# Dense experts: the gate multiplied into the hidden layer on VectorE, and all experts summed in one PSUM bank

### What does this kernel compute?

```python
x2 = _layernorm(src, ln2_g, ln2_b)
sel = jax.nn.sigmoid(x2 @ sel_w)                     # 32 experts
scores, idx = jax.lax.top_k(sel, K)                  # K = 4
gate = (jax.nn.one_hot(idx, E, dtype=sel.dtype) * scores[..., None]).sum(-2)
h = jax.nn.relu(jnp.einsum('bsd,edh->bseh', x2, keys))
moe_out = jnp.einsum('bseh,ehd,bse->bsd', h, values, gate)
return src + moe_out
```

### What does the change do?

The gate is applied between the two expert matmuls. TensorE transposes the gate of the group (512 tokens x 32 experts) into the sum bank, ScalarE copies it to SBUF and sends it to DRAM, and SyncE loads one row of it for each expert, spread over all 128 partitions, into a ring of four buffers. VectorE computes max(key product, 0) times that row out of PSUM in one 512-wide operation; ScalarE's relu is gone. TensorE adds the value products of all 32 experts in one PSUM bank, and VectorE adds that bank to `acc` once for each group. The experts begin 6 turns later in a pass (`HOLD`) and then come in three turns out of four. SyncE's loads of the second layer and GpSimd's norms are woven in turns too. The last group has two banks for the key product and one for the sum.

```diff
+SPREAD = 4
+HOLD = 6
...
+        gateT = tab[0:E1].rearrange("p t w -> p (t w)")[:, 0:GW]
...
+        spread = sb("spread", [P, SPREAD, GW])
...
+        gate_rows = nc.dram_tensor("gate_rows", [E1, GW], F32, kind="Internal").ap()
...
-        MOE_BANKS = (6,), (7,)
-        LAST_BANKS = (6, 0), (7, 1)
+        MOE_BANKS = (6,)
+        LAST_BANKS = (6, 0)
+        SUM_BANK = 7
...
-        def pe_moe(pe, g, hidden, output):
+        def pe_moe(pe, g, hidden):
 
             n = len(hidden)
 
-            pe.wait_ge(F1("sexp"), g * 2 + 2)
+            pe.wait_ge(F1("gate_ready"), g * 2 + 2)
+            pe.wait_ge(F1("sum_done"), g + 1)
+            for t in range(GT):
+                last = nc.tensor.transpose(PS[0:E1, SUM_BANK, t * P:(t + 1) * P], gate[:, t, :], ident)
+            last.then_inc(F1("gateT_mm"), 1)
+            for _ in range(HOLD):
+                yield
             for e in range(E1 + 1):
                 if e < E1:
-
+                    if not e:
+                        pe.wait_ge(F1("gateT_ready"), g + 1)
                     pe.wait_ge(F1("he_ready"), g * E1 + (e + 3 - n))
                     mm(bank(hidden[e % n]), keys[:, e, :], xT2[:], start=True, stop=True).then_inc(F1("he_mm"), 1)
                 if e:
                     pe.wait_ge(F1("he_ready"), g * E1 + (e + 2))
-
-                    pe.wait_ge(F1("acc_done"), g * E1 + (e + 2 - n))
                     for t in range(GT):
-                        last = mm(PS[:, output[(e - 1) % n], t * D:(t + 1) * D], he[:, (e - 1) % 2, t * P:(t + 1) * P],
-                                  values[:, e - 1, :], start=True, stop=True)
+                        last = mm(PS[:, SUM_BANK, t * D:(t + 1) * D], he[:, (e - 1) % 2, t * P:(t + 1) * P],
+                                  values[:, e - 1, :], start=(e == 1 and t == 0), stop=(e == E1 and t == GT - 1))
                     last.then_inc(F1("ye_mm"), 1)
                 yield
-                if e % 2:
+                if e % 3 == 1:
...
         def act_moe(a, g, hidden):
             n = len(hidden)
-            for e in range(E1 + 1):
-                if e < E1:
-                    a.wait_ge(F1("he_mm"), g * E1 + (e + 1))
-
-                    a.wait_ge(F1("ye_mm"), g * E1 + (e + 1))
-                    act(he[:, e % 2, :], bank(hidden[e % n]), ACT.Relu).then_inc(F1("he_ready"), 1)
+
+            a.wait_ge(F1("gateT_mm"), g + 1)
+            act(gateT, PS[0:E1, SUM_BANK, :], ACT.Copy).then_inc(F1("gateT_ready"), 1)
+            a.wait_ge(F1("gateT_ready"), g + 1)
+            a.dma_start(gate_rows, gateT).then_inc(F1("gate_out"), 16)
+            for _ in range(HOLD + E1 + 13):
                 yield
-                if e % 2:
-                    yield
-            yield
 
             a.wait_ge(sem("fin_ready"), g * 2 + 2)
             a.dma_start(out_v[:, bass.ds(g * GT, GT), :], acc[:]).then_inc(sem("out_done"), 16)
...
-        def dve_moe(d, ch, g, output):
-            n = len(output)
-
-            d.wait_ge(F1("gate_ready"), g * 2 + 2)
+        def dve_moe(d, ch, g, hidden):
+
+            n = len(hidden)
+
+            for _ in range(HOLD):
+                yield
             for e in range(E1 + 1):
-                if e:
-                    d.wait_ge(F1("ye_mm"), g * E1 + (e + 2))
-
-                    d.wait_ge(F1("acc_done"), g * E1 + (e + 1))
-                    for t in range(GT):
-                        last = V.scalar_tensor_tensor(acc[:, t, :], PS[:, output[(e - 1) % n], t * D:(t + 1) * D],
-                                                      gate[:, t, e - 1:e], acc[:, t, :], ALU.mult, ALU.add)
-                    last.then_inc(F1("acc_done"), 1)
+                if e < E1:
+                    d.wait_ge(F1("he_mm"), g * E1 + (e + 1))
+                    d.wait_ge(sem(f"spread_in{e % SPREAD}"), 16 * (E1 // SPREAD) * g + 16 * (e // SPREAD + 1))
+
+                    d.wait_ge(F1("ye_mm"), g * E1 + (e + 1))
+                    V.scalar_tensor_tensor(he[:, e % 2, :], bank(hidden[e % n]), 0.0, spread[:, e % SPREAD, :], ALU.max, ALU.mult)\
+                     .then_inc(F1("he_ready"), 1)
                 yield
-                if e % 2:
+                if e % 3 == 1:
                     yield
-            need_apart(d, F1("acc_done"), g * E1 + (E1 + 2))
+            d.wait_ge(F1("ye_mm"), g * E1 + (E1 + 2))
+            V.tensor_tensor(acc[:], PS[:, SUM_BANK, :].rearrange("p (t d) -> p t d", t=GT), acc[:], ALU.add).then_inc(F1("sum_done"), 1)
+            need_apart(d, F1("sum_done"), g + 2)
...
+            def sp_moe(g):
+
+                sp.wait_ge(F1("gate_out"), 16 * (g + 1))
+                for _ in range(HOLD - 3):
+                    yield
+                for e in range(E1 + 1):
+                    if e < E1:
+                        if g * E1 + e >= SPREAD:
+                            sp.wait_ge(F1("he_ready"), g * E1 + e + 3 - SPREAD)
+                        sp.dma_start(spread[:, e % SPREAD, :], gate_rows[e].partition_broadcast(P))\
+                          .then_inc(sem(f"spread_in{e % SPREAD}"), 16)
+                    yield
+                    if e % 3 == 1:
+                        yield
+
+            def sp_second(g, s):
+                if not s:
+                    sp.wait_ge(sem("y_used"), 2 * g + 2)
+                own_k = slice(ST * s * TOP0, ST * (s + 1) * TOP0)
+                sp.dma_start(yrows[:, own_k, :], made_v[:, (g * GT + ST * s) * TOP0:(g * GT + ST * (s + 1)) * TOP0, :])\
+                  .then_inc(sem(f"y_in{s}"), 16)
+                if s:
+                    sp.wait_ge(R1("v_ready"), g * 8 + 4 * GROUPS)
+                    context(g)
+                for _ in range(2):
+                    yield
+                if s and not g:
                     sp.wait_ge(sem("y_used"), 4)
                     sp.dma_start(keys, io["keys"]).then_inc(sem("kv_in"), 16)
                     sp.dma_start(values, io["values"]).then_inc(sem("kv_in"), 16)
-
+                for _ in range(18):
+                    yield
                 for t in range(ST):
-                    for s in range(STREAMS):
-                        i = ST * s + t
-                        tile(sp, sem("bd_ev_a"), g, t, s, per=2)
-                        tile(sp, sem("bd_ev_v"), g, t, s, per=2)
-                        sp.dma_start(relbuf[i], bds[s].rearrange("p r h -> p (r h)")).then_inc(sem(f"bd_out{s}"), 16)
-                    for s in range(STREAMS):
-                        i = ST * s + t
-                        sp.wait_ge(sem(f"bd_out{s}"), g * 32 + 16 * (t + 1))
-                        for j in range(2):
-                            shifted = bass.AP(relbuf_t, i * P * REL * H + j * SEQ * REL * H + (SEQ - 1) * H,
-                                              [[REL * H - H, SEQ], [1, SEQ * H]])
-                            sp.dma_start(skew[64 * j:64 * j + 64, i, :, :].rearrange("p j h -> p (j h)"), shifted)\
-                              .then_inc(sem(f"bd_in{i}"), 16)
+                    i = ST * s + t
+                    tile(sp, sem("bd_ev_a"), g, t, s, per=2)
+                    tile(sp, sem("bd_ev_v"), g, t, s, per=2)
+                    sp.dma_start(relbuf[i], bds[s].rearrange("p r h -> p (r h)")).then_inc(sem(f"bd_out{s}"), 16)
+                    yield "step"
+                    sp.wait_ge(sem(f"bd_out{s}"), g * 32 + 16 * (t + 1))
+                    for j in range(2):
+                        shifted = bass.AP(relbuf_t, i * P * REL * H + j * SEQ * REL * H + (SEQ - 1) * H,
+                                          [[REL * H - H, SEQ], [1, SEQ * H]])
+                        sp.dma_start(skew[64 * j:64 * j + 64, i, :, :].rearrange("p j h -> p (j h)"), shifted)\
+                          .then_inc(sem(f"bd_in{i}"), 16)
+                    yield
+                for _ in range(7):
+                    yield
+
+            for g in range(GROUPS):
+                alternate(lambda s: sp_second(g, s), sp_moe(g - 1) if g else None)
+            run_all(sp_moe(GROUPS - 1))
...
+            def pool_second(s):
+                for turn in range(30):
+                    if turn in (0, 5, 15, 27):
+                        for _ in range(2 if turn == 15 else 1):
+                            yield "step"
+                            answer()
+                    if turn < 29:
+                        yield
+
+            def pool_moe(g):
+                for _ in range(HOLD - 3):
+                    yield
+                for e in range(E1):
+                    yield
+                    if e % 3 == 1:
+                        yield
+                for _ in range(4):
+                    yield
+                for _ in range(STREAMS):
+                    answer()
+
             for g in range(GROUPS):
-                for i in range(LN_SECOND):
-                    norm(n + i)
-                n += LN_SECOND
-                if g:
-                    for i in range(LN_MOE):
-                        norm(n + i)
```

(46 more changed lines are left out.)

### Where does the old version spend its time?

The page is one execution under the profiler, slowest core; times in us unless marked ns, Lnnn a source line. Parts: engine busy times, 40 slices in busy tenths (PEclk is TensorE's granted clock), DMA queues, the critical chain, the costliest instruction groups (busy, mean ns, idle before and its releaser), DMA issues.

```text
span 1087.5 us, 16710 instructions
## 1 busy us (share of the span) xinstructions
PE 809.4 (74%) x5848; PEld 535.5 (49%) x5892; DVE 622.6 (57%) x1896; ACT 373.3 (34%) x722; POOL 169.0 (16%) x196
## 2 busy tenths in 40 slices
PE   4877787877477476785786985679687678697897
PEld 3554554545166244253554554456435455444575
DVE  5565555655022355646566586656577657568566
ACT  2524333252024052521253632244442126353232
POOL 0027063260736201001001001000101000100100
PEclk9999999999789698966898995699897589899699
DMA  9401010000374500530000260000081000032000
GB/s 332 170 23 30 0 39 1 20 1 0 107 230 115 203 31 2 207 102 0 1 2 1 97 212 11 1 0 2 1 268 50 2 1 1 1 138 94 10 1 11
DMA packets 43167, 68.50 MB, mean 63 GB/s; under 512 B 24348, under 2 KB 33306, under 8 KB 41947
## 3 DMA queue, kind: packets, MB, share of 16 engines
q1 hardware_dynamic: 35355, 65.79, 18.5%
q0 software_dynamic: 5632, 0.77, 0.5%
q10 hardware_dynamic: 2112, 1.05, 0.3%
HBM read 39.56 MB, written 39.26 MB: 72 GB/s over the span
## 4 chain that ended last, share of the span: by engine, by line
PE 53%; DVE 26%; issue 8%; ACT 5%; POOL 4%; DMA 3%; DVEq 0%; SPq 0%; POOLq 0%; ACTq 0%
PE PS L550 10%; PE PS L544 9%; PE PS L527 7%; DVE mx L930 4%; DVE work L931 4%; PE PS L425 3%; DVE acc L1063 3%; PE PS L410 3%; DVE work L928 3%; PE PS L419 2%; PE PS L390 2%; POOL rstd L1241 2%; PE PS L319 2%; PE PS L370 2%; ACT work L669 2%
## 5 line engine op out<-in xcount | busy, mean ns | idle before, releaser
L1063 DVE SCALAR_TENSOR_TENSOR acc<-PS,gate,acc 128x128 f32<-128x128 f32 x512 | 143.9, 343 | 130.1 <-PE PS L550 130.0
L550 PEld LDWEIGHTS PS<-late,land 128*128 128x128 f32 x1024 | 144.4, 207 | 105.1 <-issue 104.2
L527 PE MATMUL PS<-warm_b,ones_b 128*128 128x512 bf16 x476 | 152.0, 419 | 27.7 <-DMA yrows<-made_rows 17.5
L550 PE MATMUL PS<-late,land 128*128 128x128 f32 x1024 | 147.8, 291 | 30.2 <-DVE acc L1063 30.2
L544 PE MATMUL PS<-xT,late 128*128 128x512 f32 x256 | 153.3, 685 | 18.8 <-ACT land L730 13.6
L1241 POOL TENSOR_TENSOR rstd<-ve,half 128x2 f32<-128x2 f32 x64 | 43.8, 701 | 794.7 <-DVE ve L832 794.7
L730 ACT ACTIVATE land<-PS 128x512 f32<-128x512 f32 x128 | 77.0, 602 | 127.9 <-PE PS L544 127.8
L1248 POOL DMA_INDIRECT taken_rows<-tab,dest x96 | 93.8, 978 | 91.8 <-DVE dest L1003 64.1
L669 ACT ACTIVATE work<-work 128x1024 f32<-128x1024 f32 x48 | 51.0, 1064 | 143.3 <-DVE work L931 143.3
L419 PE MATMUL PS<-cst,work 128*128 128x128 f32 x384 | 55.8, 292 | 38.7 <-ACT work L669 38.7
L625 ACT ACTIVATE xT<-PS 128x256 f32<-128x256 f32 x48 | 18.5, 385 | 192.0 <-PE PS L319 192.0
(11 more groups left out here) (176 smaller groups left out, 1086.6 us busy)
## 6 DMA issues: line engine op xcount, KB each, us to landing
relbuf<-big SPq DMA_DIRECT2D x16, 1016.0 KB, 4.6
work<-in_w SPq DMA_DIRECT2D x24, 352.0 KB, 5.0
big<-relbuf SPq DMA_DIRECT2D x32, 256.0 KB, 4.1
made_rows<-yrows SPq DMA_DIRECT2D x4, 1536.0 KB, 16.1
yrows<-made_rows SPq DMA_DIRECT2D x8, 768.0 KB, 7.1
ctx<-in_ctxT SPq DMA_DIRECT2D x16, 256.0 KB
late<-taken_rows SPq DMA_DIRECT2D x8, 402.0 KB, 6.9
taken_rows<-yrows SPq DMA_DIRECT2D x2, 1536.0 KB, 7.6
```

What stands on the lines that cost most here:

```text
L527: mm(bank(bk), ones_b[:], warm_b[:], start=True, stop=True)
L550: last = mm(PS[:, output[(e - 1) % n], t * D:(t + 1) * D], he[:, (e - 1) % 2, t * P:(t + 1) * P], values[:, e - 1, :], start=True, stop=True)
L1063: last = V.scalar_tensor_tensor(acc[:, t, :], PS[:, output[(e - 1) % n], t * D:(t + 1) * D], gate[:, t, e - 1:e], acc[:, t, :], ALU.mult, ...
```

### What were the times without the change?

| | |
|---|---|
| median of 3 runs | 1090.92 us |
| profiled execution, its own time | 1089.28 us |
| its span, mean granted TensorE clock | 1087.5 us, 0.874 |
| busy: TensorE / VectorE / ScalarE / GpSimd | 809.4 / 622.6 / 373.3 / 169.0 us |
| chain that ended last: TensorE, VectorE, issue, ScalarE | 53%, 26%, 8%, 5% |
| chain: expert values L550, expert keys L544, VectorE acc L1063 | 10%, 9%, 3% |
| ScalarE relu L730, mean of one (128x512) | 0.602 us |
| timeline, last group alone at full clock: one expert, and its four accumulations | 1.75 us, 1.13 us |
| timeline, start of a pass at half clock: key product, value products of one expert | 1.91 us, 1.91 us |
| load of the expert outputs of the first layer, `yrows<-made_rows` x8 | 768.0 KB, 7.1 us to landing |

### Faster or slower?

The kernel now needs 2.4% more time.

The changed kernel takes 1117.93 us (median of 4 runs, 1111.33 to 1118.48) against 1090.27 us for the kernel before: a ratio of 1.0239, 95% interval 1.0187 to 1.0292. The forecast was 1082 us. A ratio is taken over the executions that were not disturbed, so it is not exactly the quotient of the two medians.

What follows compares the result with a forecast made beforehand. No engine was taken as full in the passes; the in-order lists of TensorE and VectorE waiting for each other set the end. Terms -24 - 8 + 13 + 10 = -9 us gave 1082 us, range 1056 to 1106.

Steps and rivals of the forecast that it cites:

- The looser coupling of VectorE and TensorE: In the loop passes, cheaper VectorE expert work and fewer waits recover accumulation time on the chain: 24 us gained of 35.
- Holding the experts back: At pass starts, taking some four experts out of a half-clock stretch, 3.8 us each instead of 1.75, gains 8 us overall.
- The late load: At pass starts, SyncE's load of second-stream first-layer outputs waits for the gate rows: 4 to 5 us a pass, 13 lost.
- The last group: There, gate transposes, copy, write and load precede the first value product: 8 us, plus 2 at the lower clock, lost.
- The strongest way to the other side: TensorE's key product waiting for VectorE eats the looser coupling's gain, leaving the serial gate path and late load: 1104 us.

### Why was the prediction wrong?

**The main cause.** The kernel went from 1090.3 to 1117.9 us because the gate, which was needed only behind an expert's value product, is now needed ahead of it. A serial path of transpose, copy, write to DRAM and spread load has to bring it there. It costs most where nothing overlaps it, in the last group, and in the loop passes it holds up a load; the experts, which the change also begins six turns later in a pass, cost the rest. The relief of VectorE and ScalarE that this buys returned nothing. The profiles show it by stretches, each pass taken from one gate product to the next:

| us | pass 1 | pass 2 | pass 3 | last group |
|---|---|---|---|---|
| kernel before | 169.4 | 174.4 | 174.2 | 63.4 |
| changed kernel | 179.6 | 177.3 | 177.4 | 74.2 |
| changed, first-layer loads ahead of the wait for the gate | 173.3 | 177.3 | 177.2 | 73.9 |
| changed, experts and tail one turn earlier | 174.3 | 174.1 | 174.1 | 72.3 |
| changed, both | 171.4 | 174.1 | 173.8 | 72.9 |
| changed, both, and the last group in the old way | | | | 64.1 |

The path of the gate is the largest single part, 10.8 us in the last group. The load of first-layer outputs that the second stream needs was queued behind the gate's write; put back, it returned 6.3 us in the first pass and nothing in the others. The later turn of the experts, and of the final sum, norm and store of the finished group (the tail) with them, cost 3.2 and 3.3 us in the second and third pass and 5.3 in the first; there it overlaps with the load, and both together returned 8.1. With the load put back, the experts one turn earlier and the last group worked in the old way, the kernel stood at 1.0008 of the kernel before (0.9970 to 1.0046); with the first two alone it was at 1.0129.

**The looser coupling of VectorE and TensorE, forecast at 24 us gained: this step failed.** The prediction took the accumulation's share of the chain, 29 us in the passes, as time that a cheaper and earlier VectorE operation would return (26 experts at 1.4 us, which are 36 us and not the 35 it names, of which it counted 24). It returned none of it: with the load put back and the experts one turn earlier, passes 2 and 3 are within 0.4 us of the kernel before and pass 1 is 2.0 us longer. VectorE's busy time fell from 113.0 to 100.9 us in the second pass and its wait for TensorE in the experts from 37.1 to 27.9. TensorE's wait only moved. In that pass it waited 10.1 us ahead of the value products in the kernel before (and 4.5 us for ScalarE ahead of the key products), 17.2 us ahead of the key products in the changed one, and 1.7 us there with the experts one turn earlier. These are the lines of the three kernels, in this order:

```profile
L550 PE MATMUL PS<-late,land 128*128 128x128 f32 x256 | 38.4, 299 | 10.1 <-DVE acc L1063 10.1
...
L557 PE MATMUL PS<-xT,late 128*128 128x512 f32 x64 | 37.5, 670 | 17.2 <-DVE land L1072 17.2
...
L557 PE MATMUL PS<-xT,late 128*128 128x512 f32 x64 | 38.5, 687 | 1.7 <-DVE land L1072 1.7
```

With almost all of that wait gone the pass took 174.1 us, against 174.4 before the change; TensorE now waited 28.9 us ahead of the attention's transposes for VectorE's norms, where it had waited 14.0 before the change. And when VectorE was relieved of the experts altogether (ScalarE's relu in its place, no gate), with 21 us less of work a pass, the passes shortened by 2.4, 0.5 and 0.0 us. The new operation took 0.69 us, close to the 0.65 forecast; only what it was worth was wrong.

**Holding the experts back, forecast at 8 us gained: this step failed.** The prediction saw that the first experts ran at the granted clock of 0.50 (1.2 GHz) and counted 3.8 us for each against 1.75. But that stretch is set by VectorE's reduction of the first-layer outputs, not by TensorE. With the load put back in time, the starts of the passes were 10.0, 12.9 and 12.8 us without any expert in them, against 10.1, 12.9 and 13.1 with them: those experts had cost nothing. TensorE's busy time there fell from 6.2 to 1.8 us, and over the whole second pass from 131.3 to 127.0, with the mean of a key product's matmul at 670 ns instead of 723, so that TensorE did need less time; but none of it came off the pass, which was 2.9 us longer. The work went into the third attention, where TensorE's busy time rose from 58.6 to 63.8 us in the second pass. It got 120 of the value products' matmul records instead of 104, at eight for an expert two experts more.

**The late load, forecast at 13 us lost: right mechanism, term too large.** The prediction counted 4 to 5 us a pass. The starts grew by 4.9 us in the first pass and by 2.2 and 1.8 in the others, 8.9 in all: in the second pass the load landed 7.9 us after the gate was ready, not the 10.1 forecast (the write took 1.65 us, not 2.3, and the load 4.4, not 5). Of these 8.9 us only 6.3 came back, all in the first pass, when the load was put back alone. That kernel took 1107.4 us, 10.5 less than the changed one, but 4.5 us of the difference of the two profiles lie ahead of the first pass, in code that is the same in both.

**The last group, forecast at 10 us lost: right in sum and in mechanism, with terms that offset each other.** It is 10.8 us longer. The first value product came 8.5 us later than before, 8 forecast, with the write of 64 KB at 3.38 us and not the 2.3 assumed from a store of 256 KB, and the load at 3.15 and not 4.1. From there to the end of the last value product it took 57.6 us instead of 53.6, as the first experts ran at a granted clock of 0.50; 2 us had been allowed for that. Behind the last value product the single sum gave 1.6 us back, 7.1 us to the end instead of 8.7, which the prediction had put at nothing. A shorter path gave a shorter group: with each gate row loaded to one partition only, the load landed in 1.4 us and the group took 71.2 us, and in the run with the experts one turn earlier, where the write landed in 1.65 us, it took 72.3. With ScalarE's relu instead of VectorE's operation, and the path kept, it took 73.5.

**The tail, not seen.** The prediction didn't ask where the final sum, norm and store of the finished group land in VectorE's list. They moved one turn, out of the shadow of the attention's last value products: from the last score addition to the add of the output it went from 13.4 to 17.4 us. Moved alone, in the kernel before, the tail lengthened the third attention by 2.5 us and the whole kernel by a ratio of 1.0015 (0.9981 to 1.0049), as the other stages gave most of it back. Experts and tail one turn earlier in the changed kernel brought 12.8 us, with 12.3 us from the last score addition to the add. These two runs don't say how the 12.8 us divide between the place of the tail and that of the experts; no run moved the one without the other there.

**The strongest way to the other side** was named as the key product's wait eating the gain, with the gate path and the late load left: 1104 us. By the prediction's own terms that is 1106 us (1082 and 24), the upper end of its range. The gain did vanish, though not through that wait: the passes were hardly shorter when VectorE had no part in the experts, and no shorter than before the change when the wait was down to 1.7 us. What went beyond is that holding the experts back gained nothing: the third attention lost 24.3 us in three passes, with its two more experts and the tail, where the first two gained 16.6.

### What carries over to other kernels?

A share of the chain isn't a recoverable time: where engines work in-order lists woven together, ask what the next longest path is, or take the operation out altogether in one run, before counting on it: here 24 us were counted and none came. Before a value is moved from behind a step to ahead of it, price the path that brings it where nothing overlaps, which is the last group here, and look for every load in the same queue that would wait with it. Work that fills an idle stretch can be free even at half the clock, as the first experts of a pass were here. And read what a change gave from the whole pass, not from the stage that it shortened: the earlier load took 2 us off two starts and nothing off their passes.

### What did the runs show of the hardware?

The write of the gate, 64 KB from 32 partitions to DRAM, did not have one price. In the three passes of the changed kernel it landed 1.65 to 1.67 us after its issue, in the last group after 3.38 us; in the last groups of the five variants of it that kept the path, it took 1.65 us once and 3.0 to 3.2 four times. The chain of pass 2 and that of the last group:

```profile
689.92 1.65 DMA gate_rows<-tab
...
1044.60 3.38 DMA gate_rows<-tab
```

Why the last one is slower was not settled. The Trainium skill, page "DMA: Bandwidth & Descriptors", section "Rules for kernel authors", says that transfers under 64 KB pay mostly overhead. At that size this case's trace agrees in the passes: the write took 1.65 us and the 256 KB store of the output 2.3 us, 1.4 times as long for four times the bytes.

Spreading one row of 2 KB over 128 partitions, 128 times in the kernel, had little effect on anything else: cut to one partition, it changed the passes by under 0.5 us each and the last group by 3.0 us. The write of the shifted scores landed in 5.0 us instead of 5.5.

Passes 2 and 3 kept to two lengths. They took 173.8 to 174.4 us in four kernels (the one before, the same with its tail late, the changed one with the experts one turn earlier, and that with the load put back too), and 176.8 to 177.7 us in four with the experts six turns late (the changed one, with the loads put back, with the gate rows to one partition, and with ScalarE's relu), although their stages differed by 2 to 3 us either way. What one stage gave another took. In pass 2 the third attention had a mean clock of 0.90 and 77.4 us with the earlier turn alone, and 0.88 and 80.6 us with the load put back too. Why a pass comes back to these lengths was not settled.
